# A projection's side work moved beside two select stages, one-hot matrices built on two engines, and a joint stage reweighted

## The edit

Keys and values of the first mixing layer leave `project_stage` and the whole `lambda_stage` goes; each becomes side work of a select stage, one node tile for each four sets, with single buffers and sums that stay open in PSUM. In the select stages VectorE builds only the lower one-hot half; ScalarE builds the upper half with two activations, relu(1 - |low - 128 - pid|). In the joint stage ScalarE weighs all four heads, VectorE's product goes, the gathers no longer wait for it, and a chunk's input is loaded before the store of the chunk ahead of it.

```diff
-        names = ["w_in", "folded", "fold_ps", "xn", "tr", "xnT", "mm", "tab_sb", "tab_out0", "tab_out1", "src_out", "kmin", "kexp",
-                 "kv_ready", "kv_mm", "end"]
+        names = ["w_in", "folded", "fold_ps", "xn", "tr", "xnT", "mm", "tab_sb", "tab_out0", "tab_out1", "src_out", "end"]
...
-                            dve.tensor_scalar(bw[w]["vv"][:, i, P:P + 1], net.const("valid")[:, bass.ds(2 * it + w, 1)], 1.0, None, ALU.mult)
-                        dve.scalar_tensor_tensor(bw[w]["ke"][:, :], KV[w][:, 0:D], 0.0, bw[w]["kx"][:, :], ALU.max, ALU.add).then_inc(s["kv_ready"], 1)
...
 
                         wait(net, pe, s["tab_sb"], n(w))
-                        products(pe, TAB[w][:, 0:264], [(xnT[:, k, :], b["w"][:, k, :]) for k in range(2)])
-                        products(pe, KV[w][:, :], [(xnT[:, k, :], b["wkv"][:, k, :]) for k in range(2)]).then_inc(s["mm"], 1)
...
+                        products(pe, TAB[w][:, 0:264], [(xnT[:, k, :], b["w"][:, k, :]) for k in range(2)]).then_inc(s["mm"], 1)
...
+        far = bf("far", G * P)
+        WIDE = P if first else D
+        if first:
+            room = net.step_dst
+            sv = buffers(nc, c, name + "_side", v=[2, P + 1])["v"]
+            sd = dict(xnT=rows(net.lam[:, :, :])[:, 0:D])
+            side_w, side_bias = weight(net.inp["m0_wkv"]), None
+        else:
+            room = spare[:, EROW:]
+            sv = buffers(nc, c, name + "_side", v=[1, D + 1])["v"]
+            b.update(buffers(nc, c, name + "_lam", bkv=[512], cols=[2, 3], acc=[2, D], sum=[2], six=[2, 6], mv=[2, 2], var=[2], rs=[2]))
+            sd = dict(xnT=room[:, 1536:1536 + D])
+            side_w = weight(net.inp["m1_wkv"])
+        wkv = room[:, 0:1024].rearrange("p (k n) -> p k n", k=2)
+        sd["xn"], sd["kx"] = room[:, 1024:1024 + D], room[:, 1280:1280 + D]
+        xnT2 = sd["xnT"].rearrange("p (k n) -> p k n", k=2)
+        TR, KV = net.PS[5], net.PS[6]
+        SUMS = [net.PS[7][:, 0:P + 1], net.PS[7][:, 132:132 + P + 1]] if first else [net.PS[4][:, 0:D + 1], net.PS[7][:, 0:D + 1]]
...
+                sp.dma_start(wkv, side_w).then_inc(s["side_w"], 16)
...
                 sp.sem_inc(s["hot"], U)
+                sp.sem_inc(s["high"], U)
                 with sp.Fori(0, SETS // U) as it:
                     for q in range(U):
                         wait(net, sp, s["hot"], it * U + q + 1)
+                        wait(net, sp, s["high"], it * U + q + 1)
                         sp.dma_start(low[:, q, :], net.lo_row[0:1, bass.ds((it * U + q) * G * P, G * P)].to_broadcast([P, G * P])).then_inc(low_in[q], 16)
...
+                def high(it, q):
+                    g = it * U + q
+                    wait(net, act, low_in[q], it * 16 + 16)
+                    wait(net, act, s["mm"], g + 1)
+                    wait(net, act, s["high"], g + U)
+                    act.activation(far[:, :], low[:, q, :], ACT.Abs, bias=b["minus"][:, :]).then_inc(s["far"], 1)
+                    wait(net, act, s["far"], g + 1)
+                    act.activation(hot[:, q, 1, :], far[:, :], ACT.Relu, bias=net.const("one"), scale=-1.0).then_inc(s["high"], 1)
+                def values(n):
+                    wait(net, act, s["kx"], n)
+                    act.activation(sv[:, :, 0:WIDE], KV[:, D:2 * D].rearrange("p (a b) -> p a b", b=WIDE), ACT.Copy)
+                    act.activation(sd["kx"], sd["kx"], ACT.Exp).then_inc(s["kexp"], 1)
+                def turned_x(n):
+                    wait(net, act, s["tr"], n)
+                    act.activation(sd["xnT"], TR[:, 0:D], ACT.Copy).then_inc(s["xnT"], 1)
+                def body(it, before):
+                    high(it, 0)
+                    high(it, 1)
+                    if before:
+                        values(it)
+                    high(it, 2)
+                    high(it, 3)
+                    turned_x(it + 1)
+                body(0, False)
+                with act.Fori(1, TILES) as it:
+                    body(it, True)
+                values(TILES)
...
+                    pool.wait_ge(s["var_ready"], 1)
+                    pool.tensor_tensor(b["rs"][:, :], b["var"][:, :], net.const("mhalf").to_broadcast([P, 2]), ALU.pow).then_inc(s["rstd_ready"], 1)
...
+                def total(n):
+                    wait(net, pe, s["kv_ready"], n)
+                    for k in range(2):
+                        ins = pe.matmul(SUMS[k], sd["kx"][:, k * P:(k + 1) * P], sv[:, k if first else 0, :], start=False, stop=False)
+                    ins.then_inc(s["sum"], 1)
+                def side(it, q, before):
+                    if q == 0:
+                        if before:
+                            total(it)
+                        wait(net, pe, s["xn"], it + 1)
+                        turned(pe, net, TR, sd["xn"], 2).then_inc(s["tr"], 1)
+                    if q == 1:
+                        wait(net, pe, s["xnT"], it + 1)
+                        for k in range(2):
+                            ins = pe.matmul(KV[:, :], xnT2[:, k, :], wkv[:, k, :], start=(k == 0), stop=(first and k == 1))
+                        if not first:
+                            ins = pe.matmul(KV[:, :], net.const("ones")[0:1, :], b["bkv"][0:1, :], start=False, stop=True)
+                        ins.then_inc(s["kv"], 1)
                     for q in range(U):
+                        wait(net, pe, s["high"], g + 1 + U)
...
+                body(0, False)
+                    body(it, True)
+                total(TILES)
+                if first:
+                    pe.matmul(net.PS[7][:, 0:264], net.zeros[:, 0:P], net.zeros[:, 0:264], start=False, stop=True).then_inc(s["sum"], 1)
...
-                    for k in range(2):
-                        ins = dve.tensor_scalar(hot[:, q, k, :], low[:, q, :], float(k * P), net.const("pid"), ALU.subtract, ALU.is_equal)
-                    ins.then_inc(s["hot"], 1)
+                    dve.tensor_scalar(hot[:, q, 0, :], low[:, q, :], net.const("pid"), None, ALU.is_equal).then_inc(s["hot"], 1)
                     dve.tensor_tensor(b["mask"][:, q % 2, :, :], net.const("iota")[:, 0:HI].unsqueeze(1).to_broadcast([P, G, HI]),
...
+                    wait(net, dve, s["kexp"], n)
+                    if first:
+                        dve.scalar_tensor_tensor(sd["kx"], KV[:, 0:D], 0.0, sd["kx"], ALU.max, ALU.add)
+                        ins = dve.tensor_scalar(sv[:, :, P], net.const("valid")[:, bass.ds(n - 1, 1)].to_broadcast([P, 2]), 1.0, None, ALU.mult)
+                    else:
+                        ins = dve.tensor_scalar(sd["kx"], sd["kx"], net.const("valid")[:, bass.ds(n - 1, 1)], None, ALU.mult)
+                    ins.then_inc(s["kv_ready"], 1)
+                def side(it, q, before):
+                    if q == 0:
+                        if before:
+                            finish(it)
+                        dve.tensor_scalar(sd["xn"], rows(net.X[:, bass.ds(it, 1), :]), net.rstd[:, bass.ds(it, 1)], net.shift[:, bass.ds(it, 1)],
+                                          ALU.mult, ALU.add).then_inc(s["xn"], 1)
+                    if q == 2:
+                        wait(net, dve, s["kv"], it + 1)
+                        if before:
+                            wait(net, dve, s["sum"], it)
+                        if first:
+                            dve.tensor_scalar(sd["kx"], KV[:, 0:D], 0.0, None, ALU.min).then_inc(s["kx"], 1)
+                        else:
+                            dve.tensor_tensor(sd["kx"], KV[:, 0:D], net.key_top[:, :], ALU.subtract).then_inc(s["kx"], 1)
...
                     if first and part == 0:
                         fine()
                     if first and part == 1:
...
                         prepare(SETS // U - 1, q + 1)
                     pick(SETS // U - 1, q)
+                    side(SETS // U - 1, q, True)
+                finish(TILES)
+                dve.wait_ge(s["sum"], TILES + 1)
+                if first:
+                    for i in range(2):
...
-def lambda_stage(nc, net):
...
     SET, SETS, RING = 4, 4, 4
...
                 sp.sem_inc(s["tr"], 1)
-                with sp.Fori(0, CHUNKS) as j:
+                def load(j):
                     wait(net, sp, s["tr"], j + 1)
+                def store(j):
                     wait(net, sp, s["yo"], j + 2)
                     sp.dma_start(net.mamba_y[bass.ds(j * CHUNK, CHUNK), :].rearrange("(a p) d -> p a d", p=PART), yo[0:PART, :, :]).then_inc(s["y_out"], 16)
+                load(0)
+                with sp.Fori(0, CHUNKS - 1) as j:
+                    load(j + 1)
+                    store(j)
+                store(CHUNKS - 1)
...
                     pool.indirect_dma_start(rows(b["got"][:, step % U, :, :]), None, net.table,
                                             bass.IndirectOffsetOnAxis(ap=net.step_src[:, step:step + 1], axis=0)).then_inc(landed[step // SET % SETS], 16)
...
-                        for h in range(A_HEADS):
```

(115 more changed lines are left out.)

111 lines of the change are left out of this document (5 added, 106 removed).

## The program it belongs to

```python
xn = _layernorm(x)                                   # x: 6250 nodes x 256, 200000 edges sorted by dst
x = x + gnn0(xn, src, dst) + mix0(xn)
x = x + ffn0(_layernorm(x))
xn = _layernorm(x)
x = x + gnn1(xn, src, dst, node_vec) + mix1(xn)
x = x + ffn1(_layernorm(x))

# mix0 (linear attention), the part that the change moves
K = elu(x @ Wk) + 1; v = x @ Wv
KV = einsum('nshd,nshv->nhdv', K, v); ksum = K.sum(axis=1)
# mix1 (lambda), the part that the change moves
sm = softmax(x @ Wk1 + bk1, axis=1)                  # over the nodes
lam = einsum('bnd,bne->bde', sm, x @ Wv1 + bv1)
bn = (lam - mean) * rsqrt(var + eps) * gamma + beta
# gnn0 and gnn1: the select stages fetch a1/a2 by src for each edge, the aggregation stages sum the rows
z = leaky_relu(a_dst[dst] + a_src[src]); e = segment_softmax(z, dst)
accum = segment_sum(e * ft[src], dst)                # 4 heads x 64
# gnn1 runs a Mamba scan over the sorted nodes too (16 states); the joint stage does both
```

## Baseline

| what | number |
|---|---|
| median of the runs | 10100.15 us (10075.53 to 10105.48) |
| the profiled execution | 10113.57 us, span 10111.8 us |
| busy: PE / DVE / ACT / POOL | 70% / 65% / 36% / 42% |
| loop of `select0` (470 to 1280 us): PE / DVE busy | 609.35 / 771.51 us of 810 |
| loop of `select1` (5002 to 5665 us): PE / DVE busy | 459.89 / 594.53 us of 663 |
| joint stage, one gather on POOL | 1023 ns mean, 1703.0 us in all |
| joint stage, VectorE's share of the weighting | 287 ns a pair of steps |

### Profiler output for the unedited kernel

One profiled execution on the slowest core, in us unless ns is written; L12 is line 12 of the kernel. 1 busy time (PEld: TensorE's weight loads), 2 busy tenths in 40 slices (PEclk: granted clock), 3 DMA queues, 4 the chain that ended last, 5 costly groups with the idle time before them and its releaser, 6 DMA issues. The chain is left out here.

```text
span 10111.8 us, 161276 instructions
## 1 busy us (share of the span) xinstructions
PE 7042.4 (70%) x43215; PEld 5045.5 (50%) x43216; DVE 6593.5 (65%) x14670; ACT 3636.2 (36%) x13157; POOL 4219.7 (42%) x4224
## 2 busy tenths in 40 slices
PE   5577716777777769887477367777787786777294
PEld 3376704555555558653266234444444442555294
DVE  2399955776767757612399867887887786675122
ACT  2100005666666653210000056665665662221031
POOL 0111046777777750000210066666666663332303
PEclk8699958888888878776699788888888887887597
DMA  1432225444444430010122233333333332000265
GB/s 46 102 77 70 65 42 125 112 112 111 112 112 112 111 95 27 22 26 2 62 83 84 79 95 89 94 94 89 90 94 93 87 93 52 23 11 5 95 212 169
DMA packets 490383, 827.68 MB, mean 82 GB/s; under 512 B 156320, under 2 KB 290175, under 8 KB 489000
## 3 DMA queue, kind: packets, MB, share of 16 engines
q0 software_dynamic: 184672, 495.03, 18.5%
q1 hardware_dynamic: 276680, 300.84, 10.4%
q10 hardware_dynamic: 28576, 27.53, 0.8%
HBM read 717.47 MB, written 107.25 MB: 82 GB/s over the span
## 5 line engine op out<-in xcount | busy, mean ns | idle before, releaser
L1848 POOL DMA_INDIRECT agg_got<-table,step_src x1664 | 1703.0, 1023 | 872.2 <-issue 445.2
L1010 POOL DMA_INDIRECT agg_got<-table,step_src x1664 | 1631.5, 980 | 523.3 <-issue 429.6
L1028 ACT ACTIVATE agg_wx<-agg_got,edge 128x65 f32<-128x65 f32 x4992 | 1255.3, 336 | 780.0 <-DMA agg_got<-table,step_src 705.1
L2069 PE MATMUL pair<-agg_wx,agg_hot 128*128 128x260 f32 x3328 | 1065.0, 451 | 446.1 <-DVE agg_wx L1949 320.4
L1076 PE MATMUL pair<-agg_wx,agg_hot 128*128 128x260 f32 x3328 | 1047.7, 450 | 454.2 <-ACT agg_wx L1028 278.2
L1867 ACT ACTIVATE agg_wx<-agg_got,edge 128x65 f32<-128x65 f32 x4992 | 1227.8, 336 | 95.1 <-PE pair L2069 52.1
L486 PE MATMUL pair<-select_tab,select_hot 128*128 128x100 bf16 x18816 | 923.0, 208 | 466.5 <-DVE select_hot L543 466.4
L486 PEld LDWEIGHTS pair<-select_tab,select_hot 128*128 128x128 bf16 x18816 | 865.4, 97 | 535.9 <-issue 535.8
L2069 PEld LDWEIGHTS pair<-agg_wx,agg_hot 128*128 128x128 f32 x3328 | 663.7, 215 | 937.7 <-issue 555.8
L1076 PEld LDWEIGHTS pair<-agg_wx,agg_hot 128*128 128x128 f32 x3328 | 680.5, 220 | 673.3 <-ACT agg_wx L1028 456.0
L727 ACT ACTIVATE edge<-edge 128x6272 f32<-128x6272 f32 x2 | 10.9, 5429 | 1934.0 <-DVE edge L851 1934.0
(11 more groups left out here) (544 smaller groups left out, 12517.6 us busy)
## 6 DMA issues: line engine op xcount, KB each, us to landing
select_low<-lo_row SPq DMA_DIRECT2D x392, 256.0 KB, 3.1
exp_w<-in_e_w SPq DMA_DIRECT2D x105, 512.0 KB, 3.4
agg_got<-table,step_src POOLq DMA_INDIRECT x3328, 2.8
slot_x<-zeros ACTq DMA_DIRECT2D x1, 13440.0 KB, 66.8
exp_x<-slot_x SPq DMA_DIRECT2D x105, 128.0 KB
slot_y<-exp_y ACTq DMA_DIRECT2D x105, 128.0 KB, 2.6
table<-proj_t_tab SPq DMA_DIRECT2D x50, 130.0 KB, 1.9
agg<-start_rec SPq DMA_DIRECT2D x2, 3136.0 KB, 11.0
```

Source lines behind the costliest of these rows:

```text
L1010: pool.indirect_dma_start(rows(b["got"][:, step % U, :, :]), None, net.table, bass.IndirectOffsetOnAxis(ap=net.step_src[:, step:step + 1], ...
L1028: ins = act.activation(b["wx"][:, q % RING, i, h, :], b["got"][:, (2 * q + i) % U, h, :], ACT.Copy, scale=net.edge[:, bass.ds((it * PAIRS ...
L1848: pool.indirect_dma_start(rows(b["got"][:, step % U, :, :]), None, net.table, bass.IndirectOffsetOnAxis(ap=net.step_src[:, step:step + 1], ...
L2069: ins = pe.matmul(A[m % 2][:, 0:DW], b["hot"][:, m % RING, i, :], b["wx"][:, m % RING, i, :, :].rearrange("p h d -> p (h d)"), start=(i == ...
```

## Measured

The kernel now needs 2.8% less time.

The changed kernel takes 9809.38 us (median; 9802.57 to 9829.44) against 10096.59 us for the kernel before: a ratio of 0.9722, 95% interval 0.9701 to 0.9743, or 287 us less by the medians. It is faster, as forecast, but 199 us above the forecast 9610 us and just above the range. The two profiled executions differ by 311 us.

The account below looks back on a forecast made before the run. The loops losing work were taken as bound by long chains over tile pairs and cold matmuls, the select stages as VectorE loops. Terms -400 - 190 + 190 - 90 = -490 gave about 9610 us, range 9450 to 9800.

Parts of the forecast that it names:

- the price of the side work in the select stages: Select stages: side work adds +1.5 us in four sets of select0, +2.5 of select1, times 49: +70 and +120 us.
- The lambda stage: Lambda loop: takes 400 us at a granted clock of 0.70 and all of it goes, -400 us.
- the projection stage: Projection loop: 350 us, keeps transposes, one product and table copies at an estimated 150 to 170 us, so -190 us.
- The wait: Select stages: after the first set TensorE waits until VectorE has picked (two operations of 0.98 us) and finished the keys.
- VectorE's exchange: Select stages: VectorE loses one build of 0.44 us a set and gains about 1.3 us in four sets, almost even.
- ScalarE's half: Select stages: two activations of about 1.15 us each, 2.3 us a set against more than 3, so not the limit.
- the early load: Joint stage, chunk starts: removes most of 93 us, and the gathers' 343 us of waiting for weights shrink too: -90 us.
- VectorE's saved product: Joint stage: VectorE's saved 0.29 us a pair gives nothing in the scan's states.
- back-to-back gathers set the state's time: Joint stage: gathers run back to back in the scan's states, 1.02 us and 0.3 us of issue.
- The way to end slower: ScalarE, in order on every path, sets the pace: 1400 us given back, ending near 10600 us; slower given 0.03.

## Afterwards

### Why the prediction was right in direction and too low by 199 us

**The cause of the outcome.** The change took 608 us out of two stages that ran before the select stages and put 474 us back into these, and the joint stage gave 153 us. The forecast had -590, +190 and -90. What failed is one term of the sum, the price of the side work in the select stages, too low by 284 us; the joint stage gave 63 us more than forecast and the two stages ahead 18 more.

**What leaves.** The lambda stage was forecast at -400 us and gave -398; the projection stage at -190 and gave -210. Reading a whole stage's length off the trace was safe, since nothing ran beside it.

**What comes back: the term that was too small.** The side work was forecast at +1.5 us in four sets of the first select stage and +2.5 in the second, 49 times each; measured were +4.4 us (217/49) and +5.2 us (257/49, of which 14 us in all lie outside the loop). The wait was named rightly: after the first of four sets TensorE stands, in order, at the sum of the finished keys until VectorE has picked that set. Its price was wrong, and in two ways.

- The forecast had no term for TensorE's clock. After 3.65 us of idle time in the first select stage the next 48 lookup matmuls took 4.14 us instead of 2.33, and the granted clock of the stage fell from 0.98 to 0.83, so part of the stage ran at 1.2 GHz instead of 2.4. With zeros multiplied during the wait, and nothing else changed, these 48 took 2.32 us and the kernel became 162 us faster, 111 of them in the first loop and 28 in the second (the rest lies in stages that this edit does not touch). So the clock was about a third of the 474 us, and most of the miss in the first stage. The Trainium skill, in TensorE: Matmul & The Clock Gate, "HAM oscillation — how this bites in real kernels", says of a loop that waits for DMA in each pass that it starts cold in each pass; this trace agrees for a wait on another engine, with 4.14 against 2.33 us.
- The delay that reaches VectorE was priced too low even at the full clock. With the zeros in the wait the two loops were still 103 and 215 us longer than before the change, against +70 and +120 forecast. VectorE had one set prepared and then stood until TensorE had done the sum, the transposes and the lookups of the next set: 3.82 us in a pass of the first stage, 4.16 in one of the second. Its waits for the lookups rose from 3 to 503 us over both stages, and its busy time in the two loops fell by 43; that makes the 457 us by which the loops became longer (from 1428 to 1884 us, first lookup matmul to last reduction). TensorE's 342 us of waiting for the keys do not come on top of this; they are what makes the lookups late.

With the sum, the transposes, the projection and VectorE's taking of the keys one set later, and the same instructions otherwise, the wait fell from 3.65 to 0.49 us, the slow set was gone, and the kernel took 9449.63 us, 392 us less. That is the main cause of what the select stages gave back: not the work but its place in TensorE's order. With no side work at all the kernel took 9201.01 us, 640 us less than the changed one; so the work in the better order is worth some 250 us.

**VectorE's exchange, and ScalarE's half.** The forecast called VectorE's exchange almost even and ScalarE not the limit. Both held. An activation of 1024 columns took 1.146 us (estimated 1.15 from a row of 448 columns). By the Trainium skill, ScalarE: Activation LUTs, "What ACT_TABLE_LOAD costs", an activation with a bias pointer takes 280 ns and 0.833 ns a column, which makes 1.13 us, an estimate; the trace agrees. Without the side work each select stage was 73 us shorter than before the change, the lost build of 0.4 us in 196 sets, with ScalarE busy 82% of the second stage's loop. With both halves back on VectorE the kernel took 89 us more, none of it in the first select stage: there the second build fitted into VectorE's waits.

**The joint stage: too small, and by the wrong route.** The forecast was -90 us, all from the early load, with VectorE's saved product worth nothing because the gathers run back to back beside the scan's states. Measured were -153 us. They run back to back there indeed, 0.30 us apart, with three heads and with four on ScalarE, but that did not hold the states: a state took 7.84 us on average before the change, 7.55 after it and 7.83 with the fourth head put back on VectorE, which makes 56 us over 195 states. So the step that back-to-back gathers set the state's time was wrong. In 15 states a chunk uses up 90 gathered rows; with three heads 88 gathers started in that time, with four 82, and the rest came from rows gathered ahead into the ring of 16 buffers. The edit that puts VectorE's product back also makes the gathers wait for it, but beside the states they never stood longer than 0.35 us; so it was the product that cost the 0.29 us, though how VectorE passes them on to the state was not taken apart.

The other 97 us are at the 13 joins, where the load lies, 79.0 us each before and 71.6 after. The forecast gave them to the early load alone, and they need both edits: 79.5 us with the late load and four heads, 77.5 with the early load and three. With three heads the 93 us that TensorE had waited for the load turned into 64 us of waiting for ScalarE's copy of the same input (26 with four). Putting the late load back cost 78 us in all, putting the fourth head back 150. Why ScalarE's copy comes late with three heads was not tried. That the 63 us which this stage gave beyond its forecast made up for part of the select stages' 284 was luck.

**The way to end slower** (ScalarE in order on every path) did not come: the gathers' waits for ScalarE fell from 354 to 216 us. Its sum does not come out either: 1400 us given back on top of 9610 makes 11010, not 10600.

### What to carry to other kernels

When work is moved beside a loop, write down where in each engine's order it stands and what it waits for there, then price the wait, not only the busy time; moving it one set further behind its producer was worth 392 us here. A wait on TensorE costs twice if the clock falls behind it, so price the matmuls after it at the lower level. An engine that looks back to back for some microseconds need not bind the stage if it runs through a ring of buffers: change one engine's share and see if the mean period of the loop's items moves, over all items and not in one stretch.

### What the runs showed of the hardware that was not expected

Matmuls of zeros in TensorE's idle time made a kernel with more work faster, 9659.86 us against 0.9722 of the same chip's 10101 us, or 9820. After 3.65 us of idle time, once in 20.5 us, 48 matmuls took 4.14 us instead of 2.33; after 2.96 us, once in 18.5 us (the second select stage), the same 48 took 2.76 us, which fits a part of them at the lower level. With both one-hot halves on VectorE the wait of the second select stage was 3.35 us, once in 20.5 us, and the 48 took 3.94 us, with a granted clock of 0.83 for the loop instead of 0.95: 0.4 us more of idle time in a pass went with 1.2 us more for the matmuls behind it.
